# The prologue of an adaLN, SSM and FFN kernel: order of the norms, warm-up matmuls, the a projection by heads, and x in four banks

### What does this kernel compute?

```python
x = L0_attn_u                                    # (4, 512, 256)
mod = (_silu(L0_c) @ L0_wmod).reshape(L0_c.shape[0], 6, 1, -1)
sa, ca, ga, sb, cb, gb = (mod[:, i] for i in range(6))
ga = (2 * (ga >= 0) - 1) * jnp.maximum(jnp.abs(ga), 0.25)
gb = (2 * (gb >= 0) - 1) * jnp.maximum(jnp.abs(gb), 0.25)
h = _layernorm(x, axis=-1) * (1 + ca) + sa
# inside the attention part, with u = h: 32 heads of 8, state 64, 4 taps
proj = u @ W_in.T
xBC, z, A_log = jnp.split(proj, [CONV_DIM, CONV_DIM + D_INNER], axis=-1)
xBC = conv(xBC) + conv_b                         # causal, depthwise, 4 taps
x, Bm, Cm = jnp.split(xBC, [D_INNER, D_INNER + NH * D_STATE], axis=-1)
a = -jax.nn.softplus(A_log).transpose(0, 2, 1)   # (batch, head, token)
Lm = jnp.exp(segsum(a))                          # exp of differences of running sums
M = jnp.einsum('blhn,bshn,bhls->bhls', Cm, Bm, Lm)
y = jnp.einsum('bhls,bshp->blhp', M, x) + D * x
out = y * jax.nn.silu(z + z_bias) @ W_out.T
# then
x = x + ga * out
h = _layernorm(x, axis=-1) * (1 + cb) + sb
x = x + gb * ffn(h)                              # SiLU gate, Walsh-Hadamard, down projection
```

### Which lines change?

TensorE multiplies zeros at the start, 20 matmuls, and 8 more after the first transposes. The modulation comes ahead of the first transposes, and all norms ahead of the x taps. The rounding of the weights of x moves from VectorE to GpSimd. The projection of a has the heads in the partitions, two batches at a time; the running sums are made by a scan on VectorE, the decays between chunks by exponentials on ScalarE and transposes. x uses four banks, and the taps of its two tiles take turns. The first projections of B and C, the transposes of x and the gate rows stand in another order, the running sums and the decay rows are stored by one DMA each instead of four, and the sums of the second batch are loaded ahead of the gates. The list of semaphores, the buffers and the waits follow.

```diff
+            load(u_sb[:, CH:2 * CH, :], u_b[1], "ld_u1")
             load(wx_raw[:], w_x, "ld_wx")
-            load(u_sb[:, CH:2 * CH, :], u_b[1], "ld_u1")
+            load(u_sb[:, 2 * CH:3 * CH, :], u_b[2], "ld_u2")
             load(wa_sb[:], w_a, "ld_wa")
-            load(u_sb[:, 2 * CH:3 * CH, :], u_b[2], "ld_u2")
...
+            store_x(0)
+            store_x(1)
+            sp.wait_ge(s["sums_done"], 1)
+            sp.dma_start(sums_d, sums_t[:]).then_inc(s["st_sums"], 16)
+            sp.wait_ge(s["st_sums"], 16)
+            sp.wait_ge(s["hlo_done"], KT * B)
...
             for j in range(JH):
                 load_sum(0, 0, j, first=True)
+            store_x(2)
+            store_x(3)
             load_group(1)
+            step(0, 1, None)
             sp.wait_ge(s["e_rows"], 1)
-            for c in range(CH):
-                sp.dma_start(e_d.rearrange("(b h) (c l) -> c h b l", b=B, c=CH)[c],
-                             e_rows[c * NH:(c + 1) * NH, :].rearrange("h (b l) -> h b l", b=B)).then_inc(s["st_e"], 16)
-
+            sp.dma_start(e_d, e_rows).then_inc(s["st_e"], 16)
...
-                        i = split_mm(ps[:, xt, :], wx_hi[:, xt, kt, :], wx_lo[:, xt, kt, :],
+                        i = split_mm(ps[:, GT * (b % 2) + xt, :], wx_hi[:, xt, kt, :], wx_lo[:, xt, kt, :],
...
-            def a_project(b):
-
-                pe.wait_ge(s["h32_done"], KT * (b + 1))
-                for c in range(CH):
-                    t = b * CH + c
-                    for kt in range(KT):
-                        i = mm(ps[:, 6, t * NH:(t + 1) * NH], h32[:, b % 2, kt, c * P:(c + 1) * P], wa_sb[:, kt, :],
-                               start=(kt == 0), stop=(kt == KT - 1))
-                i.then_inc(s["a_mm"], 1)
+            def a_project(b0):
+
+                pe.wait_ge(s["h32_done"], KT * (b0 + 2))
+                for kt in range(KT):
+                    for b in (b0, b0 + 1):
+                        i = mm(ps[b * NH:(b + 1) * NH, 6, :], wa_sb[:, kt, :], h32[:, b % 2, kt, :],
+                               start=(kt == 0), stop=(kt == KT - 1), skip_group_check=True)
+                        if kt == KT - 1:
+                            i.then_inc(s["a_mm"], 1)
...
+            def p_transposes():
+
+                pe.wait_ge(s["sums_done"], 1)
+                for c in range(CH):
+                    i = nc.tensor.transpose(ps[:, 7, c * P:(c + 1) * P], sums_t[:, c * P:(c + 1) * P], ident)
+                i.then_inc(s["ptok_mm"], 1)
+
+            def decay_transposes():
+
+                pe.wait_ge(s["sp_done"], 1)
+                pe.wait_ge(s["p_copy"], 1)
+                pe.wait_ge(s["decT_done"], NV)
+                for v in range(NV):
+                    i = nc.tensor.transpose(ps[:, 6 + v // 4, (v % 4) * P:(v % 4 + 1) * P], dec_t[:, v, :], ident)
+                i.then_inc(s["dk_mm"], 1)
+
+            def warm(n):
+
+                for k in range(n):
+                    mm(ps[:, 5, :], zeros[:, 0:P], zeros[:], start=True, stop=True)
...
+            pe.wait_ge(s["zero_set"], 1)
+            warm(20)
+            pe.wait_ge(s["ld_wmod"], 16)
+            modulation((0, 1), 0)
             pe.wait_ge(s["ld_cst"], 16)
             norm_transposes(0)
-            pe.wait_ge(s["ld_wmod"], 16)
-            modulation((0, 1), 0)
+            warm(8)
+            norm_transposes(1)
+            norm_transposes(2)
+            pe.wait_ge(s["ld_wa"], 16)
+            a_project(0)
             pe.wait_ge(s["mod_ev"], 2)
             pe.wait_ge(s["wx_split"], 2)
-            pe.wait_ge(s["ld_wa"], 16)
-            for b in range(B):
-                if b + 1 < B:
-                    norm_transposes(b + 1)
-                a_project(b)
-                x_project(b)
-                if b:
-                    x_transposes(b - 1)
-            x_transposes(B - 1)
-
-            pe.wait_ge(s["xtaps"], 3 * 2 * B)
-            proj(0, 0, 1)
+            x_project(0)
+            norm_transposes(3)
+            x_project(1)
+            a_project(2)
+            x_project(2)
+            x_transposes(0)
+            x_project(3)
             pe.wait_ge(s["ld_wmod2"], 16)
             modulation((3, 4), 7)
-
-
-            pe.wait_ge(s["sp_done"], 1)
+            x_transposes(1)
             pe.wait_ge(s["mod_ev"], 4)
-            mm(ps[:, 7, :], triu, sp_a[:].rearrange("p b c h -> p (b c h)"), start=True,
-               stop=True).then_inc(s["ptok_mm"], 1)
-            pe.wait_ge(s["xtok_ev"], 2 * B)
-            for c in range(CH - 1):
-                for t in range(CH - 1 - c):
-                    v = V0[c] + t
-                    o = ps[:, 4 + v // 3, (v % 3) * B * NH:(v % 3 + 1) * B * NH]
-                    i = mm(o, strict, sp_a[:, :, c, :], start=True, stop=(t == 0))
-                    for k in range(t):
-                        i = mm(o, ones, sp_a[:, :, c + 1 + k, :], start=False, stop=(k == t - 1))
-            i.then_inc(s["dk_mm"], 1)
+            p_transposes()
+            proj(0, 0, 1)
+            proj(0, 0, 0)
+            x_transposes(2)
+            decay_transposes()
+            proj(0, 0, 3)
+            proj(0, 0, 2)
+            x_transposes(3)
+            gate_rows()
...
-            pe.wait_ge(s["p_copy"], 1)
...
             act.wait_ge(s["mod_ev"], 2)
+            h_parts(0)
+            h_parts(1)
             act.wait_ge(s["ld_conv"], 16)
-            h_parts(0)
-            for b in range(B):
-                if b + 1 < B:
-                    h_parts(b + 1)
-                x_tap(b)
-                if b:
-                    x_evacuate(b - 1)
-
-
+            h_parts(2)
+            x_tap(0, 0)
+            x_tap(0, 1)
+            h_parts(3)
+            x_tap(1, 0)
+            x_tap(1, 1)
             act.wait_ge(s["a_mm"], B)
-            af(a_abs[:], ps[:, 6, :], ACT.Abs).then_inc(s["abs_done"], 1)
+            af(a_abs, ps[:, 6, :], ACT.Abs).then_inc(s["abs_done"], 1)
             act.wait_ge(s["abs_done"], 1)
-            af(a_exp[:], a_abs[:], ACT.Exp, scale=-1.0).then_inc(s["aexp_done"], 1)
+            af(a_exp, a_abs, ACT.Exp, scale=-1.0).then_inc(s["aexp_done"], 1)
+            x_tap(2, 0)
             act.wait_ge(s["aexp_done"], 1)
-            af(a_exp[:], a_exp[:], ACT.Ln, bias=1.0).then_inc(s["aln_done"], 1)
-            x_evacuate(B - 1)
+            af(a_exp, a_exp, ACT.Ln, bias=1.0).then_inc(s["aln_done"], 1)
+            x_tap(2, 1)
+            x_evacuate(0)
+            x_tap(3, 0)
...
+            act.wait_ge(s["sums_done"], 1)
+            for c in range(CH - 1):
+                for v in range(V0[c], V0[c] + CH - 1 - c):
+                    act.wait_ge(s["totals"], c + 1)
+                    af(dec_t[:, v, :], sums_t[:, c * P:(c + 1) * P], ACT.Exp,
+                       bias=totals[:, v:v + 1]).then_inc(s["decT_done"], 1)
+            x_tap(3, 1)
+            x_evacuate(1)
             act.wait_ge(s["cwa"], 1)
             act.wait_ge(s["st_x0"], 16 * GT)
+            act.wait_ge(s["xT_mm"], GT)
             last_tap(0, 0, 1)
+            last_tap(0, 0, 0)
+            x_evacuate(2)
             act.wait_ge(s["dk_mm"], 1)
-            for k in range(2):
-                i = af(dec[:, 3 * k:3 * k + 3, :, :].rearrange("p v b h -> p (v b h)"), ps[:, 4 + k, 0:3 * B * NH],
-                       ACT.Exp, scale=-1.0)
-            i.then_inc(s["dec_done"], 1)
-            act.wait_ge(s["sumsT_mm"], 1)
-            nc.scalar.copy(sums_t[:], ps[:, 6, :]).then_inc(s["sumsT_ev"], 1)
+            nc.scalar.copy(dec[:, 0:4].rearrange("p v b h -> p (v b h)"), ps[:, 6, :]).then_inc(s["dec_done"], 1)
+            nc.scalar.copy(dec[:, 4:6].rearrange("p v b h -> p (v b h)"), ps[:, 7, 0:2 * P]).then_inc(s["dec_done"], 1)
+            last_tap(0, 0, 3)
+            last_tap(0, 0, 2)
+            x_evacuate(3)
...
             statistics1(0)
             normalise1(0)
-            dve.wait_ge(s["ld_wx"], 16)
-            nc.vector.tensor_copy(wx_hi[:], wx_raw[:]).then_inc(s["wx_split"], 1)
-            dve.wait_ge(s["wx_split"], 1)
-            tt(wx_lo[:], wx_raw[:], wx_hi[:].bitcast(F32), ALU.subtract).then_inc(s["wx_split"], 1)
             statistics1(1)
             modulation(0)
+            statistics1(2)
             normalise1(1)
-            statistics1(2)
             normalise1(2)
             statistics1(3)
+            normalise1(3)
             dve.wait_ge(s["ld_conv"], 16)
-            x_taps(0)
-            normalise1(3)
-            for b in range(1, B):
-                x_taps(b)
-
+            for b in range(2):
+                for k in range(TAPS - 1):
+                    x_tap(b, 0, k)
+                    x_tap(b, 1, k)
+            x_tap(2, 0, 0)
             dve.wait_ge(s["aln_done"], 1)
-            stt(sp_a[:].rearrange("p b c h -> p (b c h)"), ps[:, 6, :], 0.0, a_exp[:], ALU.max,
-                ALU.add).then_inc(s["sp_done"], 1)
+            stt(sp_a[:], ps[:, 6, :], 0.0, a_exp, ALU.max, ALU.add).then_inc(s["sp_done"], 1)
```

(186 more changed lines are left out.)

58 lines of the change are left out of this document (15 added, 43 removed).

### What does the profiler show before the change?

The page is one execution under the profiler, slowest core; times in us unless marked ns, Lnnn a source line. Parts: engine busy times, 40 slices in busy tenths (PEclk is TensorE's granted clock), DMA queues, the critical chain, the costliest instruction groups (busy, mean ns, idle before and its releaser), DMA issues.

```text
span 596.6 us, 18151 instructions
## 1 busy us (share of the span) xinstructions
PE 568.3 (95%) x6730; PEld 463.2 (78%) x6730; DVE 472.3 (79%) x750; ACT 385.8 (65%) x955; POOL 203.0 (34%) x373
## 2 busy tenths in 40 slices
PE   3898989999999999999999999999999898998997
PEld 3786667777777777777777777777678887987987
DVE  4885979989999999998999999999765656637443
ACT  1556768788788788788788788788552233223240
POOL 2460247446346346568325325326000000000000
PEclk9998999999999999999999999999999999999999
DMA  8620654443343345443343345646623024100101
GB/s 281 238 93 36 178 179 120 126 148 127 117 144 133 113 145 157 155 152 114 117 145 133 114 145 148 200 116 191 171 89 94 13 71 141 36 2 1 36 1 35
DMA packets 40380, 70.93 MB, mean 119 GB/s; under 512 B 4628, under 2 KB 11924, under 8 KB 40088
## 3 DMA queue, kind: packets, MB, share of 16 engines
q1 hardware_dynamic: 40344, 70.47, 36.9%
HBM read 57.34 MB, written 13.12 MB: 118 GB/s over the span
## 4 chain that ended last, share of the span: by engine, by line
PE 79%; DVE 9%; issue 4%; DMA 3%; ACT 2%; POOL 2%; SPq 1%; DVEq 0%; ACTq 0%; POOLq 0%
PE ps L326 16%; PE ps L328 15%; PE ps L327 15%; PE ps L468 10%; PE ps L510 4%; PE ps L451 4%; PE ps L501 4%; PE ps L487 4%; PE ps L583 2%; DVE acc L946 2%; DMA sums<-running_sums 1%; DVE acc L1018 1%; DVE xn L924 1%; DVE hid_lo L1157 1%; PE ps L337 1%
## 5 line engine op out<-in xcount | busy, mean ns | idle before, releaser
L1018 DVE SCALAR_TENSOR_TENSOR acc<-ps,cw_dve,acc 128x510 f32<-128x510 f32 (+2 forms) x384 | 259.5, 739 | 7.7 <-ACT acc L729 6.6
L759 ACT ACTIVATE decay<-sums,p_slot 128x128 f32<-128x128 f32 x512 | 160.5, 397 | 4.8 <-POOL sums L1269 4.0
L1269 POOL TENSOR_SCALAR_AFFINE_SELECT sums<-sums 128x512 f32<-128x512 f32 x128 | 81.8, 641 | 186.5 <-DMA sums<-running_sums 186.0
L729 ACT ACTIVATE acc<-ps,cw_act 128x512 f32<-128x512 f32 x128 | 92.9, 774 | 48.2 <-PE ps L510 44.4
L326 PE MATMUL ps<-ht_hi,wg_hi 128*128 128x512 f32 x256 | 107.5, 420 | 1.9 <-POOL wg_lo L1219 1.0
L328 PE MATMUL ps<-ht_hi,wg_lo 128*128 128x512 f32 x256 | 101.6, 397 | 0.0
L327 PE MATMUL ps<-ht_lo,wg_hi 128*128 128x512 f32 x256 | 101.3, 396 | 0.0
L1006 DVE TENSOR_TENSOR mix<-ps,decay 128x1024 f32<-128x1024 f32 x64 | 78.0, 1218 | 21.8 <-PE ps L468 20.6
L468 PE MATMUL ps<-acc 64*64 64x64 f32 (+1 forms) x2048 | 69.8, 255 | 0.0
L863 ACT ACTIVATE silu_sb<-ps 128x512 f32<-128x512 f32 x32 | 19.1, 598 | 77.2 <-PE ps L328 77.2
L468 PEld LDWEIGHTS ps<-acc 64*64 64x64 f32 x2048 | 54.3, 132 | 8.9 <-issue 8.2
(11 more groups left out here) (132 smaller groups left out, 910.3 us busy)
## 6 DMA issues: line engine op xcount, KB each, us to landing
sums<-running_sums SPq DMA_DIRECT2D x128, 256.0 KB, 3.3
y_parts<-yt_sb SPq DMA_DIRECT2D x32, 256.0 KB, 2.0
wg_raw<-in_w_bc SPq DMA_DIRECT2D x8, 512.0 KB, 4.7
stage<-y_parts SPq DMA_DIRECT2D x16, 256.0 KB, 4.4
u_sb<-in_u SPq DMA_DIRECT2D x4, 512.0 KB, 8.0
stage<-in_w SPq DMA_DIRECT2D x1, 2048.0 KB, 14.4
x_channels<-acc SPq DMA_DIRECT2D x8, 256.0 KB, 2.0
ee<-decay_rows SPq DMA_DIRECT2D x8, 256.0 KB, 4.2
```

The costliest lines, as they stand in the source:

```text
L729: af(acc[:, b % 2, t, :], ps[:, PROJ_BANK[t], :], ACT.Identity, bias=cw_act[:, t, 1:2], scale=cw_act[:, t, 0:1]).then_inc(s[f"tap_a{t}"], 1)
L759: i = af(decay[:, j, c * P:(c + 1) * P], sums[:, j, c * P:(c + 1) * P], ACT.Exp, scale=-1.0, bias=p_slot[:, b * CH + c, j:j + 1])
L1018: stt(a[:, d:], ps[:, PROJ_BANK[t], 0:L - d], cw_dve[:, t, TAPS - 1 - d:TAPS - d], a[:, d:], ALU.mult, ALU.add).then_inc(s[f"taps{t}"], 1)
L1269: gp.affine_select(out=v, in_=v, compare_op=ALU.is_ge, fill=FAR, base=0, pattern=[[0, CH], [1, P]], channel_multiplier=-1).then_inc(s["mas ...
```

### What were the times without the change?

| | before |
|---|---|
| time, median of 3 runs | 599.52 us (598.53 to 604.2) |
| the profiled execution's own time | 598.38 us |
| its span | 596.6 us |
| TensorE busy (share of the span) | 568.3 us (95%) |
| VectorE | 472.3 us (79%) |
| ScalarE | 385.8 us (65%) |
| GpSimd | 203.0 us (34%) |
| chain that ended last, share by engine | PE 79%, DVE 9%, issue 4%, DMA 3%, ACT 2%, POOL 2% |
| granted TensorE clock, mean | 0.997 |

### What happened to the run time?

Run time went down by 2.7%.

The changed kernel takes 585.1 us (median of 4 runs, 584.53 to 585.7), the kernel before 600.85 us in the runs beside it (598.53 to 604.2): a ratio of 0.973, 95% interval 0.968 to 0.979, so faster by 2.1 to 3.2%. The spans of the two profiled executions, 596.6 and 582.7 us, differ by 13.9 us; the rest of the 15.75 us between the medians lies in the scatter of the kernel before, whose profiled execution shows a mean granted clock of 0.997, while the executions of it beside the experiments that took 601 us and more show 0.985 to 0.994.

A forecast was written before the change was run, and what follows sets the result against it. TensorE paces the unchanged steady loop, so the prediction asked when the loop starts, set by a prologue thread mostly over VectorE: 9.7 + 2.7 - 2 = 10.4 us, plus half a microsecond of clock; 599.5 - 11 is about 588.5 us, range 583 to 594.5.

The forecast's parts named there:

- The holes of VectorE from 40 to 64 us: Prologue: VectorE works 14.3 of 24 us; banks, taps in turn and spread projections should close most of 9.7 us idle.
- the thread that ends last: Prologue: chain from the x taps at 26.13 us through the taps of first batch and group, mostly over VectorE.
- The fourth norm moved ahead: Prologue: moving the fourth normalisation ahead of the taps takes another 2.65 us off the thread that ends last.
- 2 us more for the scans: Prologue, VectorE: scans and small companions add about 2 us, estimated at two or three times a plain 512-element pass.
- The first x tap "hardly earlier": Prologue: the first tap starts hardly earlier, since three batches are now normalised before x is projected.
- The loads of the running sums "also move ahead": Behind the gates: the load that landed only at 78.6 us also moves ahead; no size given.
- the sum: Prologue terms added: 9.7 for holes plus 2.7 for the norm minus 2 for scans, 10.4 us gained.
- the gain of 11 us: Whole kernel: 10.4 us plus another half microsecond of clock, all kept since TensorE is then close to full.
- Half a microsecond for a busier TensorE: From 48 to 64 us: granted clock of 0.84 and 0.95, losing up to 1.7 us, may rise for half a microsecond.
- The way to the other side: Projection of a: eight matmuls in series take 14.2 us against 9.1; about 597 us, no change (within 1%: 0.12).

### Why was the prediction right on the whole, and which steps missed?

The main cause is two waits that the change shortens together. The first: before the change, the way from the last x tap (48.9 us) to the first transposes of B in the pipeline (66.0 us) was a series in which VectorE, TensorE and ScalarE waited for one another, 17.1 us long; the change makes it 7.2 us. The second: before the change, the sums of the second batch were loaded behind the decay rows and the gates and were masked by GpSimd only at 78.8 us, and the third mix of scores and decays, the first of that batch, waited for them until 86.7 us; it now comes at 73.4 us. At that mix the changed kernel is 13.3 us ahead, and 14.0 us at the last copy of y.

That these are the two waits is shown by two distances. In all three kernels with the loads behind the gates the third mix comes 7.9 us after the mask (78.79 and 86.70 us before the change, 74.30 and 82.22 in the old kernel with early sums, 73.26 and 81.18 in the changed kernel with the loads put back). In the changed kernel and its three variants that keep the loads ahead it comes 18.5 us after the first transposes of B, wherever these stand (54.9, 55.9, 61.8 or 67.9 us).

No single part carries the gain. With x back in two banks (and its tiles tapped one after the other) the kernel took 599.3 us instead of 585.1, 14.2 us more; with the loads of the running sums back behind the gates, 595.0 us, 9.9 more; with the softplus and the scan back behind the taps, 593.3 us, 8.2 more. These add up to 32 us, twice the gain, as each part put back alone brings on another last wait. In the old kernel, early sums and projections in a row alone gave 5.8 of the 15.7 us. Whether the norms ahead of the taps, the projection of a by heads or the rounding on GpSimd pay by themselves was not run.

- **The holes of VectorE from 40 to 64 us, priced at 9.7 us: right in place and nearly in size.** The start of the pipeline moved by 11.1 us, 9.9 of them behind the last x tap. From 40 to 56 us VectorE has 1.3 us of holes instead of 6.6. But the prediction had the thread that ends last run mostly over VectorE, and from 59.5 to 78.6 us it ran over SyncE's queue.
- **The fourth norm moved ahead (2.65 us less) and 2 us more for the scans: the net was about right, by other parts.** The stretch of the x taps went from 22.8 to 20.6 us. It now holds 2.9 us of other work: the scan (1.22) and its totals (0.29) are new, 1.5 us instead of the 2 us forecast; softplus (0.69) and the copy of the sums (0.68) stood behind the taps before. The scan of 512 elements takes 1.22 us where a plain pass of that size takes 0.69.
- **The first x tap "hardly earlier": it came 0.9 us later.** Three batches are normalised ahead of the first projection of x.
- **The loads of the running sums "also move ahead", with no term in the sum: this is the step that failed.** It was taken for a by-product, and the gain of 11 us could not have come without it. With the loads put back behind the gates the first transposes of B still come 10.2 us sooner than in the kernel before, but the third mix only 5.5 us sooner, and the kernel takes 9.9 us more than the changed one: the gates leave late, behind the taps of VectorE, and the sums wait for them. On top of the 11.1 us, the move takes away the 2.2 us that the kernel before lost between the first transposes of B and the third mix (20.7 us against 18.5), and these are missing from the sum. In the old kernel with early sums the same move gave nothing (594.9 against 594.6 us), as there the sums of the third batch became the next wait. The price of a queue's order belongs to the schedule in which it stands.
- **Half a microsecond for a busier TensorE: the zeros gave none** (585.3 us without them, 585.1 with). After the zeros TensorE was idle from 12.9 to 15.8 us, and its granted clock was 0.50 from 15.4 to 22.2 us. The fall between 53.4 and 56.8 us of the old kernel is gone with and without zeros (1.00 from 25 us to the end of the output stage). Ahead of that fall TensorE had waited 0.95, 1.57 and 0.42 us and had done 8 matmuls of four columns; which of these brought it on was not tried. The Trainium skill, TensorE: Matmul & The Clock Gate, in the section Why this matters for your kernels, advises against idle gaps between bursts of matmuls, as they bring the slow clock back; by that rule the zeros help only as far as the next gap, and the traces agree: the slow level came in the wait that ended at 15.8 us, and with x in two banks with waits of 3.7 and 3.9 us.
- **The way to the other side, a projection of a that takes 14.2 us in series: its price was wrong twice.** The 1.8 us for one matmul of 512 columns were read where the granted clock fell to 0.50 (at 53.4 us, 0.3 us after its start); at a granted clock of 1.00, in the old kernel with early sums, the same matmul took 1.13 us. The gate rows of the changed kernel bear that out: four matmuls of 256 columns in 1.89 us make an estimate of 0.95 us for 512 columns and of 7.6 us for all eight. And the batches of a pair do run side by side: at a granted clock of 1.00 the four matmuls of 512 columns of the second pair took 1.91 us, half of the 3.8 us that the estimate gives in series, and their records start in twos, within 0.01 us of each other and 0.43 us from two to two. So the condition on which the way to the other side stood did not hold. The same page of the Trainium skill, in the same section, says that outputs of 32 partitions each at steps of 32 let such matmuls run at the same time, and gives 2.38 times the speed for three; here it is 2 times for two by this estimate, so the trace agrees.

The range of 583 to 594.5 us held the 585.1. The gain came out 5 us larger than forecast between medians, and 3 us larger between the spans.

### What carries over to other kernels?

Look for the stretch ahead of a pipeline in which each engine in turn is idle, and follow the order of each engine through it. A buffer or a bank that is held too long, one operation late in an engine's list, or one load behind another on a queue can each cost the whole gain of the others. To see which of two chains a step hangs on, look for the distance that stays the same from run to run: here 7.9 us from the mask or 18.5 us from the transposes. Take a term of the sum from the new schedule: ask of each wait what will be in front of it once the rest is gone. Before using a matmul's duration as a price, look at the granted clock of its own microsecond.

### What did the runs show of the hardware that was not expected?

- A wait costs twice on TensorE. After idle stretches of 3.7 and 3.9 us (x in two banks) the granted clock was 0.50 and the projections stood 0.43 us apart, for about 3 and 6 us.
- The granted clock in the records can hide a slow start. In the kernel without zeros it reads 1.00 from 8 to 24 us, while the first modulation took 3.55 us and the transposes 1.94 to 1.97 us for eight, the pace that elsewhere goes with 0.50. In the old kernel the x projections stood 0.43 us apart until 26.0 us at a recorded 1.00. The durations tell more than the column there.
- Transposes follow the clock as matmuls do: eight took 1.03 to 1.07 us at the fast pace and 1.94 to 1.97 us at the slow one.
